# Weights of the later stages issued by the sync engine instead of GpSimd, behind the first context

**Profile.** One profiled execution on the slowest core, in us unless ns is written; L12 is line 12 of the kernel. 1 busy time (PEld: TensorE's weight loads), 2 busy tenths in 40 slices (PEclk: granted clock), 3 DMA queues, 4 the chain that ended last, 5 costly groups with the idle time before them and its releaser, 6 DMA issues.

```text
span 2268.8 us, 32809 instructions
## 1 busy us (share of the span) xinstructions
PE 1830.6 (81%) x11738; PEld 1403.5 (62%) x11738; DVE 1011.1 (45%) x2346; ACT 721.8 (32%) x1721; POOL 975.6 (43%) x980
## 2 busy tenths in 40 slices
PE   3669689970999999599999996499936898547997
PEld 2557566550888888366767665399925565335664
DVE  2444469733222221155555554233224686344773
ACT  1222136520222222043434441123312455113654
POOL 4110244135466664255555455506656775113210
PEclk9789869755999999799999996699975798667999
DMA  4190076422555555100000002207727452014441
GB/s 149 54 334 0 13 97 96 53 80 74 159 192 192 193 192 181 31 17 14 14 13 14 5 1 82 88 1 242 223 59 105 81 71 31 0 17 76 69 76 40
DMA packets 123417, 194.46 MB, mean 86 GB/s; under 512 B 12129, under 2 KB 99169, under 8 KB 122561
## 3 DMA queue, kind: packets, MB, share of 16 engines
q1 hardware_dynamic: 94288, 144.84, 26.8%
q0 software_dynamic: 8480, 26.65, 3.9%
q10 hardware_dynamic: 20496, 20.97, 2.8%
HBM read 109.84 MB, written 43.52 MB: 68 GB/s over the span
## 4 chain that ended last, share of the span: by engine, by line
PE 63%; issue 17%; DVE 8%; POOL 6%; SPq 2%; ACT 2%; DMA 2%; DVEq 0%; POOLq 0%; ACTq 0%
PE bank L2286 9%; PE bank L1818 6%; PE bank L2073 6%; PE bank L1936 6%; PE bank L1819 5%; PE bank L1820 5%; PE bank L2107 4%; PE bank L1951 3%; PE bank L1924 3%; PE bank L1916 3%; PE bank L1975 2%; PE bank L1963 2%; DVE nmf L1179 2%; SPq L594 1%; PE bank L2134 1%
## 5 line engine op out<-in xcount | busy, mean ns | idle before, releaser
L1179 DVE TENSOR_REDUCE nmf<-bank 128x2 f32<-128x512 f32 x384 | 257.1, 688 | 153.9 <-PE bank L2073 148.7
L1669 ACT ACTIVATE pT<-bank 128x512 f32<-128x512 f32 x384 | 225.4, 595 | 239.2 <-PE bank L2087 235.4
L1421 DVE TENSOR_TENSOR arena<-sil,bank 128x256 f32<-128x256 f32 x216 | 91.0, 421 | 381.2 <-ACT sil L1753 349.2
L1818 PE MATMUL bank<-split,ewl 128*128 128x256 f32 x818 | 245.5, 300 | 9.6 <-DVE split L1411 9.6
L1820 PE MATMUL bank<-split,ewh 128*128 128x256 f32 x818 | 233.2, 285 | 0.5 <-issue 0.5
L1819 PE MATMUL bank<-split,ewh 128*128 128x256 f32 x818 | 233.1, 285 | 0.3 <-issue 0.3
L2073 PE MATMUL bank<-kpack,qpack 48*128 48x256 f32 (+1 forms) x768 | 202.0, 366 | 36.9 <-DVE nmf L1179 20.4
L2286 PE MATMUL bank<-ew,arena 128*128 128x256 f32 (+1 forms) x864 | 211.3, 390 | 25.3 <-DVE arena L1421 23.2
L843 POOL TENSOR_TENSOR ewl<-ew,ewh 128x1536 fp32r<-128x1536 f32 (+1 forms) x71 | 206.8, 2913 | 5.7
L2073 PEld LDWEIGHTS bank<-kpack,qpack 48*128 48x128 f32 (+1 forms) x768 | 127.3, 217 | 124.3 <-DVE nmf L1179 57.0
L2087 PE MATMUL bank<-qpack,kpack 50*128 50x256 f32 (+1 forms) x768 | 194.9, 355 | 4.2 <-ACT pT L1669 4.1
(11 more groups left out here) (415 smaller groups left out, 3738.5 us busy)
## 6 DMA issues: line engine op xcount, KB each, us to landing
ew<-in_we SPq DMA_DIRECT2D x46, 768.0 KB, 4.6
rows_by_expert<-mrow ACTq DMA_DIRECT2D x1, 20480.0 KB, 62.3
qpack<-qhl SPq DMA_DIRECT2D x144, 128.0 KB
kpack<-khl SPq DMA_DIRECT2D x144, 128.0 KB
ew<-in_we SPq DMA_DIRECT2D x23, 640.0 KB, 5.6
ew<-in_we SPq DMA_DIRECT2D x25, 512.0 KB, 4.4
arena<-rows_by_expert SPq DMA_DIRECT2D x46, 256.0 KB, 3.8
rows_by_expert<-arena SPq DMA_DIRECT2D x46, 256.0 KB, 4.0
```

Of the source, the lines that this page charges most:

```text
L1179: V.tensor_reduce(nmf[:, c, :, j, r], bank[h % 2][:, :].rearrange("p (t k) -> p t k", t=T), AXX, ALU.max, negate=True).then_inc(m["mx"], 1)
L1421: tt(r.hid[n % s.slots][rr, :], sil[n % 4][rr, :], bank[n % 4][rr, c0:c0 + ROWS], ALU.mult)\
L1669: A(pT16[i % 8][:, :], bank[2 + h % 2][:, :], ACT.Exp, scale=s.qscale).then_inc(m["e"], 1)
L1818: mm(out_, al, bh, start=start, stop=False)
```

**Starting point.**

| what | before |
|---|---|
| median of 3 runs | 2246.14 us (2236.69 to 2255.66) |
| profiled execution, its own time | 2270.66 us |
| its span | 2268.8 us |
| PE busy | 1830.6 us, 81% |
| DVE busy | 1011.1 us, 45% |
| POOL busy | 975.6 us, 43% |
| ACT busy | 721.8 us, 32% |
| mean granted TensorE clock | 0.867 of full speed |

**Reference program.**

```python
x = x + tanh(g_xattn[0]) * L0_xattn(layernorm(x), ctx)   # cosine similarity of two projections
x = x + tanh(g_ffn[0])   * L0_ffn(layernorm(x))          # dense feed-forward, then a layer norm
x = x + tanh(g_xattn[1]) * L1_xattn(layernorm(x), ctx)   # 16 heads of 16, masked
x = x + tanh(g_ffn[1])   * L1_ffn(layernorm(x))          # 8 experts, top 2
x = x + tanh(g_xattn[2]) * L2_xattn(layernorm(x), ctx)   # 16 heads of 64
x = x + tanh(g_ffn[2])   * L2_ffn(layernorm(x))          # 8 experts, top 2, and 2 shared
x = x + tanh(g_xattn[3]) * L3_xattn(layernorm(x), ctx)   # 16 heads of 16, biases, clipping
x = x + tanh(g_ffn[3])   * L3_ffn(layernorm(x))          # self-attention with registers and a guide
```

**Patch.** The two loads of the second stage's weights and all further loads that GpSimd issued at the start are issued by the sync engine, right after the first context, in the same order. The loads that GpSimd issues later in the kernel (`later2`, `later`) stay where they are.

```diff
-            def contexts(name, sem_in, sem_used, per):
+            def contexts(name, sem_in, sem_used, per, then):
 
                 if n_phase[name] > 1:
                     sp.wait_ge(g["phase"], n_phase[name] - 1)
                 sp.dma_start(ct[:, :, :], a["ctxT"][0, :, :, :]).then_inc(sem_in, 16)
+                then()
                 with sp.Fori(1, B) as n:
                     sp.wait_ge(sem_used, n * per)
                     sp.dma_start(ct[:, :, :], a["ctxT"][n, :, :, :]).then_inc(sem_in, 16)
 
-            contexts("l0x", l0x["ct"], l0x["vt"], 1)
+            def weights_of_all():
+
+                sp.dma_start(w01, a["w01"]).then_inc(g["w0f_in"], 16)
+                sp.dma_start(w02, a["w02"]).then_inc(g["w0f_in"], 16)
+                loads = [(b01[:, :], a["b01"]), (b02[:, :], a["b02"].partition_broadcast(P)),
...
+                for dst, src in loads:
+                    sp.dma_start(dst, src).then_inc(g["att_in"], 16)
+                g["n_loads"] = len(loads)
+
+            contexts("l0x", l0x["ct"], l0x["vt"], 1, weights_of_all)
...
-            pool.dma_start(w01, a["w01"]).then_inc(g["w0f_in"], 16)
-            pool.dma_start(w02, a["w02"]).then_inc(g["w0f_in"], 16)
-            loads = [(b01[:, :], a["b01"]), (b02[:, :], a["b02"].partition_broadcast(P)),
...
-            for dst, src in loads:
-                pool.dma_start(dst, src).then_inc(g["att_in"], 16)
-            g["n_loads"] = len(loads)
-
```

More of the change, by code:

```diff
@@ L510, in contexts @@
                     sp.dma_start(ct[:, :, :], a["ctxT"][n, :, :, :]).then_inc(sem_in, 16)
-            contexts("l0x", l0x["ct"], l0x["vt"], 1)
+            def weights_of_all():
+                sp.dma_start(w01, a["w01"]).then_inc(g["w0f_in"], 16)
+                sp.dma_start(w02, a["w02"]).then_inc(g["w0f_in"], 16)
+                loads = [(b01[:, :], a["b01"]), (b02[:, :], a["b02"].partition_broadcast(P)),
+                         (gam[:, :], a["gamma"].partition_broadcast(P)), (bet[:, :], a["beta"].partition_broadcast(P)),
+                         (mask_u8[:, :], a["mask"].partition_broadcast(P))]
+                loads += [(raw1[:, 0, :, :], a["wq_l1x"]), (raw1[0:CK, 1, :, :], a["wk_l1x"]),
+                          (raw1[0:CK, 2, :, :], a["wv_l1x"])]
+                loads += [(bo["l2x"][:, :], a["bo_l2x"].partition_broadcast(P))]
+                loads += [(raw["l3f"][:, w, :, :], a[f"{v}_l3f"]) for w, v in enumerate(("wq", "wk", "wv"))]
+                for s in (L3X, L3F):
+                    loads += [(wo[s.name][:, :, :], a[f"wo_{s.name}"]),
+                              (bo[s.name][:, :], a[f"bo_{s.name}"].partition_broadcast(P))]
+                loads += [(bq3[:, :], a["bq3"]), (bk3[:, :], a["bk3"]), (bv3[:, :], a["bv3"]),
+                          (wg1[:, :, :], a["wg1"]), (wg2[:, :, :], a["wg2"]), (gb2[:, :], a["gb2"].partition_broadcast(P)),
+                          (wqs[:, :, :], a["wqs"]), (qg[:, :], a["qg"].partition_broadcast(P))]
+                for dst, src in loads:
+                    sp.dma_start(dst, src).then_inc(g["att_in"], 16)
+                g["n_loads"] = len(loads)
+            contexts("l0x", l0x["ct"], l0x["vt"], 1, weights_of_all)
             def load_set(s, w, src, free_up=None, free_down=None):
```

**After the run.** New time over old: 0.9965, so close to no change.

| what | before | after |
|---|---|---|
| median of 20 runs | 2247.65 us (2236.69 to 2258.0) | 2240.12 us (2232.14 to 2250.15) |
| ratio, after to before | | 0.9965, 95% interval 0.9949 to 0.9981 |
| profiled execution, its own time | 2270.66 us | 2234.53 us |
| its span | 2268.8 us | 2232.7 us |
| POOL busy | 975.6 us | 962.2 us |

The kernel is 7.5 us faster (2247.65 - 2240.12), by the interval between 4.3 and 11.5 us. The two profiled spans differ by 36 us, which is not the change: the profiled execution of before was longer than every one of its 20 timed runs. POOL's busy time is 13.4 us less, close to the 14.1 us of the moved issues: in these profiles GpSimd's issuing does count as busy, contrary to what is said above (from 15 to 20 us of the kernel before, where it only issues, POOL is busy all 5.00 us).

The account below looks back on a forecast made before the run. The prediction took the first 30 us to be a chain of single steps held up by GpSimd's issuing of weight loads; 2246.1 - 7.8 = 2238.3 us. It predicted 2238 us, 8 times in 10 between 2224 and 2253.

Parts of the forecast that it names:

- the issuing on GpSimd, not the landing of the weights, lies on the path: First 30 us: GpSimd's weight issues, about 0.54 us each, the last at 25.54 us, hold the root until 26.10 us.
- the root can start at about 18.3 us: GpSimd's first root: without the issues it starts once the variances are there, so some 7.8 us go.
- the rival in the prediction: Start: all 7.6 MB mixed at 330 GB/s, VectorE 12 us late, root at 30 us, about 2250 us; no separate chance.
- the weights are needed only past 120 us, and the second context isn't held up: Sync engine: some 27 issues of about half a microsecond from 6.3 us end before the second context at about 27.7 us.
- the gain is carried to the end: Rest of the kernel: nothing later changes its order, so the whole 7.8 us remains, 0.35% less.

Follow-up runs that it names:

- the kernel with twenty powers: The changed kernel with GpSimd kept busy by twenty extra powers on a scratch tile ahead of its first root: 2288.66 us, ratio 1.0181.

**Why the prediction was right.**

The kernel became 7.5 us faster (2247.65 to 2240.12 us, ratio 0.9965, interval 0.9949 to 0.9981) because GpSimd was free when VectorE asked it for the first root. That root is the power of -0.5 of the variances, and no row is normalised without it, so that TensorE waits for it too. It started at 26.10 us before and at 19.24 us after. 7.8 us and 2238 us had been forecast; that the measured 7.5 us lies so near is partly luck, since the interval runs from 4.3 to 11.5 us and the root itself moved by 6.86 us.

- *The step "the issuing on GpSimd, not the landing of the weights, lies on the path"* held. Before, the root started right behind the last issue; after, behind 10.07 us of waiting for VectorE. With GpSimd kept busy by other work until the root began at 27.19 us, and the loads left on the sync engine, the kernel took 2248.5 us, the time of before. With the loads left on GpSimd but spread over its idle stretches, the first root came at 18.22 us and the third stage began within 0.5 us of where it does after the change; the timed ratio of 0.9985 (0.9966 to 1.0003) is compatible with the whole gain, but doesn't prove it alone. In the kernel before, the 26 issues took 14.1 us (12.00 to 26.08 us) and began 2.8 us after GpSimd's last constant; together that put the root 7.9 us behind the variances, which were written at 18.18 us. The Trainium skill says in "DMA: Bandwidth & Descriptors", section "Issuing engines are not separate DMA queues", that transfers of all issuing engines run on the same 16 engines, and that another issuing engine saves only the time to issue, usually small beside the transfer. The runs agree that the time to issue is what was saved; here, at 14.1 us, it wasn't small.
- *The step "the root can start at about 18.3 us"* was 0.9 us too early. Had VectorE started on the statistics at 11.44 us as before, it would have been right; it started at 12.41 us, because it waits for the gates (two loads of 2 KB, whose tanh is taken first), and these landed later with two loads of 1024 KB right behind them. With those two issued last it started at 11.59 us and the root at 18.42 us, in a single run. This 1 us is what was left of the rival in the prediction, a start 12 us late because the weights share the DMA engines with the input and the gates: the input itself landed at 9.2 us with the weights on GpSimd and at 9.3 us with the weights behind it on the sync engine.
- *The step "the weights are needed only past 120 us, and the second context isn't held up"* held, by a small margin: the sync engine took 18.2 us for the loads (6.58 to 24.8 us), more than half a microsecond each, and the context of the second batch was due at 27.68 us. With the loads moved one context later they did hold up the third context, by 0.38 us.
- *The step "the gain is carried to the end"* held within what can be measured. With GpSimd kept busy until the first root came 42.8 us later than before, the time was 39.8 us longer (interval 33 to 48 us). In the profiles the change's shift is 6.86 us at the first root and 5.58 us at the start of the third stage; 1.05 us of the difference is TensorE's busy time in the first stage (46.01 us after, 44.96 us before), whose reason is open; it differs as much (46.27 us, for 44.96 us) in the kernel before with the statistics started earlier, whose first root comes at the same time (26.08 us).
- *Not every load had to move.* The root starts at the later of two chains, statistics and issuing. With ten loads left on GpSimd the kernel took 2239.9 us (ratio 0.9965), as with all moved, though the root came 0.66 us later. Starting the statistics 2 us earlier brought nothing in the kernel before (ratio 1.0001); starting them 3 us earlier in the kernel after brought the root 3.1 us forward.

**What to carry to other kernels.**

GpSimd issuing transfers did nothing else meanwhile: look at what the rest of the chip asks of an engine first, and put the issues behind that, or on an engine that nobody waits for; here only the issuing that outlasted the engine's own wait cost anything. When such a hold-up is gone, the next one in the chain is worth the same care: here the wait for two small gate loads and the single large input transfer. With that wait moved and the input in four transfers the root came another 6.6 us earlier, and the median of 7 runs was another 10 us lower (2230.1 us).

**What the runs showed of the hardware.**

- A load takes about 0.53 us of GpSimd's time to issue, whatever its size (0.53 us for 1 KB, 0.54 us for 256 KB; the first one 0.86 us), but on the sync engine between 0.43 and 1.86 us, so that the 26 took 18.2 us there and 14.1 us on GpSimd. "Perfetto Trace Analysis" of the Trainium skill, section "DMA Instruction — SWDGE (GPSIMD)", says that the row of such an issue ends with the writing of the descriptors and not with the transfer. The trace agrees: about 0.54 us in the row, 6.3 to 9.6 us until the transfer landed.
- The gates, two loads of 2 KB, could first be used at 11.05 us before and at 12.02 us after, when they were issued behind the input of 2048 KB; issued ahead of it, at 4.00 us.
- GpSimd's first load began 2.8 us after its last constant in the kernel before and 5.1 us after it in the one with ten loads left, with nothing in the timeline that it waited for; behind a power it began at once. The DMA view has one packet on the instruction queue at 10.0 us in the first and at 12.45 us in the second, 1.8 to 2.0 us ahead of that load, and as far ahead in the two other kernels that issue there (9.8 us for 11.69 us, 10.1 us for 11.98 us). That GpSimd waited for its code is likely by this, but not shown.
- The time of a run goes with its mean granted TensorE clock: 1.3 us less for each 0.001 more, over 205 runs. Differences of 4 us between kernels show at equal clock (levels good to about 1 us) and not in the ratios of 12 runs, whose intervals are about 0.2% (4 us) to either side.
- Where the weights came one context later, four 128x256 matmuls took 2.08 us at 42 us, and 1.13 us at 54.7 us, with a granted clock of 1.00 (that of 2.4 GHz) in the profile's windows around both (34 to 46 us and 46 to 57 us); the same four took 2.08 us too at 79.9 us in the kernel with twenty powers, again at a granted clock of 1.00 and with only 39 GB/s of transfers in the window (78 to 83 us), so it isn't the landing of the weights that slows them. Why the earlier ones ran at about half the pace isn't shown.
